# The adapter product with x stationary, and the first group's weights loaded and split ahead of it

### What is the reference?

```python
def _L0_cond_ref(x, weight, adapter_ids):
    return jnp.einsum('bij,bkj->bik', x, weight[adapter_ids])     # weight (16, 512, 512)
...
x = x + _L0_cond_ref(x, L0_cond_weight, itok_B_1_14)              # this is y
...
q, k, v = x Wq', x Wk', x Wv'          # 32 heads of q, 8 of k and v, DIM 128
q = rope(rmsnorm(q, q_norm_w), pos); k = rope(rmsnorm(k, k_norm_w), pos)
k_all = concat(k_cache[block_table], k); v_all = concat(v_cache[block_table], v)
probs = softmax(where(valid, q k_all' / sqrt(128), -1e30))
x = x + (probs v_all) Wo'
```

### What does the change do?

Group 0's weights are loaded like those of every group, by SyncE right behind x; GpSimd's two loads are gone, and the next loads wait for the adapter's gathers. The query weights of group 0 are split in four pieces of full width, all of the first group's splits standing ahead of y's in program order. The adapter product has xT stationary and 256 columns of the adapter moving. Its result is copied by ScalarE (first half) and VectorE (second half) to out_sb, turned by TensorE in two pairs, and split from there. The later turn and copies of y are gone. Warming products after x become eight instead of two.

```diff
@@ loads, SyncE and GpSimd
-            sp.wait_ge(adapter_loaded[0], 16)
-            sp.dma_start(w_raw[:, 0, :, QW // 2:QW], qkv_w_t[0, :, :, QW // 2:QW]).then_inc(wq_loaded[0], 16)
-
-            sp.wait_ge(wq_first_loaded, 16)
+            load_w(0)
+
+            for part in range(ADAPTER_PARTS):
+                sp.wait_ge(adapter_loaded[part], 16)
             load_w(1)
-            sp.wait_ge(wkv_loaded[1], 16)
             load_w(2)
...
-            pool.dma_start(w_raw[:, 0, :, QW:], qkv_w_t[0, :, :, QW:]).then_inc(wkv_first_loaded, 16)
-            pool.dma_start(w_raw[:, 0, :, 0:QW // 2], qkv_w_t[0, :, :, 0:QW // 2]).then_inc(wq_first_loaded, 16)
@@ ScalarE
-            def keep_y():
-                act.wait_ge(y_turned, 1)
-
-                act.wait_ge(tables_done, 2)
-                act.activation(out_sb[:, :], ps_scores[:, 0, :], ACT.Copy).then_inc(y_kept, 1)
-
-            def copy_y():
-
-                for i in range(2):
-                    act.wait_ge(yT_lo_done, i + 1)
-                    half = yT[:, i * HC // 2:(i + 1) * HC // 2, :].rearrange("p c s -> p (c s)")
-                    act.activation(half, ps_l0[i][:, 0:Y_HALF], ACT.Copy).then_inc(yT_done, 1)
...
+            for i in range(WKV_PIECES):
+                wkv_high(0, i)
             act.wait_ge(angles_done, 1)
...
+            for i in range(HC):
+                wq_high(0, i)
+            act.wait_ge(l0_done, 1)
+            act.activation(out_sb[:, 0:Y_HALF], ps_l0[0], ACT.Copy).then_inc(y_kept_act, 1)
             for i in range(2):
-
-                wkv_high(0, i)
-                act.wait_ge(l0_done, i + 1)
+                act.wait_ge(y_turned, i + 1)
                 half = yT_hi[:, i * HC // 2:(i + 1) * HC // 2, :].rearrange("p c s -> p (c s)")
-                act.activation(half, ps_l0[i][:, 0:Y_HALF], ACT.Copy).then_inc(yT_hi_done, 1)
-            for i in range(2 * HC - 2):
-                wq_high(0, i)
+                act.activation(half, ps_yT[i], ACT.Copy).then_inc(yT_hi_done, 1)
@@ VectorE
+            for i in range(WKV_PIECES):
+                wkv_low(0, i)
             dve.wait_ge(norms_loaded, 32)
...
+            wq_low(0, 0)
             rotation(0, rot_q)
             rotation(1, rot_k).then_inc(tables_done, 1)
+            wq_low(0, 1)
             make_mask()
+            wq_low(0, 2)
+            wq_low(0, 3)
+            dve.wait_ge(l0_done, 2)
+            dve.tensor_copy(out_sb[:, Y_HALF:], ps_l0[1]).then_inc(y_kept_dve, 1)
             for i in range(2):
-                wkv_low(0, i)
                 dve.wait_ge(yT_hi_done, i + 1)
                 half = slice(i * HC // 2, (i + 1) * HC // 2)
-                dve.tensor_tensor(yT_lo[:, half, :].rearrange("p c s -> p (c s)"), ps_l0[i][:, 0:Y_HALF],
+                dve.tensor_tensor(yT_lo[:, half, :].rearrange("p c s -> p (c s)"), ps_yT[i],
                                   yT_hi[:, half, :].rearrange("p c s -> p (c s)").bitcast(F32), ALU.subtract
                                   ).then_inc(yT_lo_done, 1)
-            for i in range(2 * HC - 2):
-                wq_low(0, i)
@@ TensorE
-            for i in range(2):
-                x_half = xT[:, i * HC // 2:(i + 1) * HC // 2, :].rearrange("p c s -> p (c s)")
-                pe.matmul(ps_l0[i][:, 0:Y_HALF], ident[:, :], x_half, start=True, stop=False)
+            for c in range(HC):
+                i, j = divmod(c, HC // 2)
+                pe.matmul(ps_l0[i][:, j * P:(j + 1) * P], xT[:, c, :], ident[:, :], start=(j == 0), stop=False)
             warm_up(WARM_AFTER_X, ps_pv)
             for part in range(ADAPTER_PARTS):
                 pe.wait_ge(adapter_loaded[part], 16)
-                for o in range(HC):
-                    i, j = divmod(o, HC // 2)
+                for i in range(2):
                     for c in range(part * CPA, (part + 1) * CPA):
-                        last = pe.matmul(ps_l0[i][:, j * SEQ:(j + 1) * SEQ], adapter_w[:, c, o * P:(o + 1) * P], xT[:, c, :],
-                                         start=False, stop=(c == HC - 1 and j == HC // 2 - 1))
-                    if part == ADAPTER_PARTS - 1 and j == HC // 2 - 1:
+                        last = pe.matmul(ps_l0[i], xT[:, c, :], adapter_w[:, c, i * Y_HALF:(i + 1) * Y_HALF],
+                                         start=False, stop=(c == HC - 1))
+                    if part == ADAPTER_PARTS - 1:
                         last.then_inc(l0_done, 1)
+
+            def turn_y(i):
+                pe.wait_ge((y_kept_act, y_kept_dve)[i], 1)
+                for j in range(HC // 2):
+                    c = i * HC // 2 + j
+                    last = pe.transpose(ps_yT[i][:, j * SEQ:(j + 1) * SEQ], out_sb[:, c * P:(c + 1) * P], ident[:, :])
+                last.then_inc(y_turned, 1)
+
+            for i in range(2):
+                turn_y(i)
...
-WARM_BEFORE_X, WARM_AFTER_X, WARM_BEFORE_SCORES = 8, 2, (3, 5)
+WARM_BEFORE_X, WARM_AFTER_X, WARM_BEFORE_SCORES = 8, 8, (3, 5)
```

More of the change, by code:

```diff
@@ L139, in wq_pieces @@
         def wq_pieces(g):
-            columns = [slice(j * HPP * DIM, (j + 1) * HPP * DIM) for j in range(2)] if g == 0 else [slice(0, QW)]
-            return [(c, part) for part in columns for c in range(HC)]
+            return [(c, slice(0, QW)) for c in range(HC)]
         def wq_before(g):
@@ L155, in wq_pool_before @@
             return wq_before(g) - wq_dve_before(g)
-        yT = sb("yT", [P, HC, SEQ])
         yT_hi = sb("yT_hi", [P, HC, SEQ], F32R)
@@ L202, in adapter_paged_attention @@
         angle, turns, rest, sin_t, cos_t = (sb(name, [P, HALF]) for name in ("angle", "turns", "rest", "sin_t", "cos_t"))
-        key_f = out_sb[:, 0:CACHED]
+        key_f = probs[:, 0, :, :].rearrange("p h k -> p (h k)")[:, 0:CACHED]
         exp_ahead = sb("exp_ahead", [P, 1])
@@ L233, in adapter_paged_attention @@
         ps_kn = ps_kv[:, KVW:KVW + SEQ]
-        ps_l0 = (ps_scores[:, 0, :], ps_scores[:, 1, :])
+        ps_l0 = (ps_scores[:, 0, 0:Y_HALF], ps_scores[:, 1, 0:Y_HALF])
+        ps_yT = (ps_turn[1][:, 0:Y_HALF], ps_turn[0][:, 0:Y_HALF])
         ints_loaded = sem("ints_loaded")
@@ L241, in adapter_paged_attention @@
         wkv_loaded = [sem(f"wkv_loaded{i}") for i in range(2)]
-        wkv_first_loaded = sem("wkv_first_loaded")
-        wq_first_loaded = sem("wq_first_loaded")
         wq_loaded = [sem(f"wq_loaded{i}") for i in range(2)]
@@ L259, in adapter_paged_attention @@
         l0_done = sem("l0_done")
-        yT_done = sem("yT_done")
         y_turned = sem("y_turned")
-        y_kept = sem("y_kept")
+        y_kept_act = sem("y_kept_act")
+        y_kept_dve = sem("y_kept_dve")
         yT_hi_done = sem("yT_hi_done")
@@ L557, in wq_high @@
                 c, columns = wq_pieces(g)[i]
-                if g == 0 and i == 0:
-                    act.wait_ge(wq_first_loaded, 16)
-                elif i == len(wq_pieces(g)) - HC:
+                if i == 0:
                     act.wait_ge(wq_loaded[g % 2], 16 * (g // 2 + 1))
@@ L568, in wkv_high @@
                 if j == 0:
[L569 to L572, removed]
+                    act.wait_ge(wkv_loaded[g % 2], 16 * (g // 2 + 1))
+                    if g > 0:
                         act.wait_ge(kv_done, g)
@@ L723, in step @@
                     square_k(m)
-                if m == 0:
-                    for i in range(2 * HC - 2, 2 * HC):
-                        wq_high(0, i)
                 if prev:
@@ L741, in step @@
                     exponent(n, 2)
-                if m == 0:
-                    copy_y()
                 if nxt:
@@ L763, in step @@
                     wkv_high(1, 0)
-                    keep_y()
                     queries_high(0, 1)
@@ L782, in table, with wq_low, wkv_low @@
                 dve.wait_ge(table_op, done[0])
+            def wq_low(g, i):
+                c, columns = wq_pieces(g)[i]
+                dve.wait_ge(wq_hi_done, wq_before(g) + i + 1)
+                dve.tensor_tensor(w_lo[:, c, columns], w_raw[:, g % 2, c, columns], w_hi[:, c, columns].bitcast(F32),
+                                  ALU.subtract).then_inc(wq_lo_dve, 1)
+            def wkv_low(g, j):
+                dve.wait_ge(wkv_hi_done, WKV_PIECES * g + j + 1)
+                piece = slice(j * CPP, (j + 1) * CPP)
+                dve.tensor_tensor(w_lo[:, piece, QW:], w_raw[:, g % 2, piece, QW:], w_hi[:, piece, QW:].bitcast(F32),
+                                  ALU.subtract).then_inc(wkv_lo_done, 1)
             dve.memset(warm[:, :], 1.0).then_inc(warm_made, 1)
@@ L829, in make_mask @@
                                   ).then_inc(tables_done, 1)
[L831 to L841, removed]
             def wo_low(g, h):
@@ L1009, in last_values @@
                 outputs_low(LAST)
-                dve.wait_ge(y_kept, 1)
+                dve.wait_ge(y_kept_act, 1)
+                dve.wait_ge(y_kept_dve, 1)
                 dve.wait_ge(out_done, GROUPS)
@@ L1125, in scores_high @@
```

(11 more changed lines are left out.)

### What does the profiler show before the change?

One profiled execution on the slowest core, in us unless ns is written; L12 is line 12 of the kernel. 1 busy time (PEld: TensorE's weight loads), 2 busy tenths in 40 slices (PEclk: granted clock), 3 DMA queues, 4 the chain that ended last, 5 costly groups with the idle time before them and its releaser, 6 DMA issues.

```text
span 188.2 us, 3018 instructions; the slowest of 8 cores (175.4 to 188.2 us)
## 1 busy us (share of the span) xinstructions
PE 173.7 (92%) x985; PEld 154.6 (82%) x985; DVE 141.1 (75%) x316; ACT 124.2 (66%) x328; POOL 138.7 (74%) x151
## 2 busy tenths in 40 slices
PE   6529988899998999999999999999999999999993
PEld 2229867778796899889988999899989998988891
DVE  2542899969999799787788778877887776578541
ACT  2302789369684968698678876887688755676440
POOL 3870179759998999988599959995999697862050
PEclk9856999678888888888888888888888888888888
DMA  2599979999995073569990576051004100320001
GB/s 45 88 298 329 317 211 258 328 311 330 271 240 199 0 251 112 198 195 250 322 323 31 188 207 166 0 164 59 3 2 139 84 0 3 110 115 0 3 0 56
DMA packets 12943, 29.19 MB, mean 155 GB/s; under 512 B 1024, under 2 KB 5632, under 8 KB 11904
## 3 DMA queue, kind: packets, MB, share of 16 engines
q1 hardware_dynamic: 10704, 22.55, 39.5%
q0 software_dynamic: 1792, 6.29, 11.1%
q10 hardware_dynamic: 432, 0.16, 0.5%
HBM read 27.69 MB, written 1.31 MB: 154 GB/s over the span
## 4 chain that ended last, share of the span: by engine, by line
PE 71%; DVE 11%; DMA 11%; POOL 2%; issue 1%; ACT 1%; DVEq 0%
PE ps_early L1207 5%; PE ps_early L1234 5%; PE ps_late L1169 5%; PE ps_early L1227 5%; DMA w_raw<-qkv_w_t 5%; PE ps_early L1228 5%; PE ps_late L1170 5%; PE ps_late L1171 5%; PE ps_out L1274 4%; PE ps_out L1278 4%; PE ps_out L1275 4%; DMA probs<-adapter_w_t,adapter_at 4%; DVE w_lo L834 4%; PE ps_scores L1153 4%; PE ps_scores L1140 4%; PE ps_scores L1145 4%
## 5 line engine op out<-in xcount | busy, mean ns | idle before, releaser
L415 POOL TENSOR_SCALAR probs<-probs,row_inv 128x640 f32<-128x640 f32 x32 | 36.3, 1133 | 6.7 <-DVE row_inv L866 6.5
L858 DVE CUSTOM_DVE_ANT_0 probs<-ps_scores,mask,rstd 128x640 f32<-128x640 f32 x28 | 24.7, 881 | 12.7 <-PE ps_scores L1153 12.4
L588 ACT ACTIVATE probs<-probs,lowest 128x640 f32<-128x640 f32 x32 | 26.6, 831 | 9.7 <-DVE lowest L858 9.7
L409 POOL TENSOR_TENSOR wo_lo<-wo_raw,wo_hi 128x512 fp32r<-128x512 f32 x16 | 20.5, 1290 | 15.8 <-ACT wo_hi L583 15.8
L1169 PE MATMUL ps_late<-w_lo,yT_hi 128*128 128x256 f32 x88 | 27.5, 312 | 2.2 <-DVE w_lo L834 1.9
L1171 PE MATMUL ps_late<-w_hi,yT_lo 128*128 128x256 f32 x88 | 26.7, 304 | 0.0
L1170 PE MATMUL ps_late<-w_hi,yT_hi 128*128 128x256 f32 x88 | 26.7, 304 | 0.0
L583 ACT ACTIVATE wo_hi<-wo_raw 128x512 fp32r<-128x512 f32 x32 | 18.9, 627 | 4.6 <-PE ps_out L1278 4.6
L1169 PEld LDWEIGHTS ps_late<-w_lo,yT_hi 128*128 128x128 f32 x88 | 19.2, 218 | 3.4 <-DVE w_lo L834 2.3
L565 ACT ACTIVATE w_hi<-w_raw 128x512 fp32r<-128x512 f32 (+1 forms) x36 | 18.6, 581 | 1.0 <-DMA w_raw<-qkv_w_t 1.0
L1171 PEld LDWEIGHTS ps_late<-w_hi,yT_lo 128*128 128x128 f32 x88 | 19.3, 219 | 0.0
(11 more groups left out here) (175 smaller groups left out, 489.8 us busy)
## 6 DMA issues: line engine op xcount, KB each, us to landing
wo_raw<-out_w_t SPq DMA_DIRECT2D x8, 1024.0 KB, 9.0
w_raw<-qkv_w_t SPq DMA_DIRECT2D x7, 1024.0 KB, 11.7
w_raw<-qkv_w_t SPq DMA_DIRECT2D x8, 512.0 KB, 8.4
w_raw<-qkv_w_t POOLq DMA_DIRECT2D x2, 512.0 KB, 8.9
kt_turned<-kt_raw SPq DMA_DIRECT2D x1, 1024.0 KB, 4.5
probs<-x_t SPq DMA_DIRECT2D x1, 256.0 KB, 5.7
out<-out_sb SPq DMA_DIRECT2D x2, 128.0 KB, 1.8
kv_raw<-kv_cache,kv_at POOLq DMA_INDIRECT x8, 8.4
```

The lines of the kernel that those rows point to most:

```text
L409: pool.tensor_tensor(wo_lo[:, h, :], wo_raw[:, g % 2, h, :], wo_hi[:, h, :].bitcast(F32), ALU.subtract).then_inc(wo_lo_pool, 1)
L415: pool.tensor_scalar(row, row, row_inv[:, n % 2, h:h + 1], 1.0, ALU.mult, ALU.mult).then_inc(normed, 1)
L588: act.activation(row, row, ACT.Exp, bias=lowest[:, n % 2, h:h + 1], scale=-1.0, accum_out=row_sum[:, n % 2, h:h + 1]).then_inc(exp_done, 1)
L858: dve.tensor_tensor_reduce(probs[:, s, h, :].rearrange("p (j k) -> p j k", j=2), score_banks(n, h)[:, :, 0:KHALF], mask[:, :].rearrange("p ...
```

### How fast was the old version?

| | |
|---|---|
| measured time, slowest core, median of 3 | 179.42 us |
| profiled execution, span of its slowest core (core 3) | 188.2 us |
| spans of the eight cores in it | 175.5, 176.8, 188.2, 188.2, 187.8, 188.1, 175.4, 176.6 us |
| busy share on core 3 | PE 92%, DVE 75%, ACT 66%, POOL 74% |
| granted clock, cores 0 and 3 | 0.990 and 0.830 |
| chain that ended last | PE 71%, DVE 11%, DMA 11% |

### What was predicted before the run?

TensorE was taken to bound the kernel from about 28 us, transfers and splits before that. Adapter at 12.9, product to 16.7, projections from 17.9 to 22.6 against 24.1 save 1.5 us: 179.4 becomes 177.9 us, range 176.5 to 179.7.

### Faster or slower?

New time over old: 1.027, so slower.

The kernel after takes 184.42 us (183.94 for its quickest run) against 179.5 us before: the ratio is 1.027, with a 95% interval of 1.0233 to 1.0306. It was forecast 1.5 us faster and became 4.9 us slower. One of the four runs took 195.0 us because two of its cores ran at a lower clock, and in the first three experiments cores 0 to 3 did so with every kernel, the one before too, so that there only the slowest span of cores 4 to 7 is compared.

A forecast was written before the change was run, and what follows sets the result against it.

The forecast's parts named there:

- room in the queues at the start: Start-up transfers: only 73 GB/s from 6 to 8 us against 328 later, so weights asked for at once would fit.
- the adapter 1.2 us later: Adapter landing on core 0: behind 1.5 MB of weights, 12.9 us in place of 11.7.
- The product: Adapter product on core 0: same columns, 3.8 us with eight warming products, ending at 16.7 us.
- The way of y from its ready first half to the first projection: Between product and projections: first half ready some 0.9 us before product end; copy, transposes and split take 2.1 us.
- the projections with their allowance: Group 0's query projections: 36 products at 0.12 us take 4.3 us, plus 0.4 for clock or waits, ending at 22.6.
- The way to slower: Start-up: weights share engines with adapter rows, adapter 4 us late, low-clock product, longer copy: about 181 us; slower chance 0.14.
- the quicker figure: Adapter product: core 3's 3.84 us rather than core 0's half-clock 5.47, to be kept by eight warming products.
- The wait for query weights between projections: Group 0's query projections: 1.5 to 2 us of TensorE waiting, to be removed.
- What lies behind group 0's query projection: Later stages, bound by TensorE: should start earlier by the same 1.5 us.

The follow-up runs named there:

- the first three experiments: New order of loads alone on the kernel before, 179.85 us; new product alone on the kernel before, 176.25 us; cached key/value gathers held back on the kernel after, 183.95 us.

### Why was the prediction wrong?

**The main cause: the weights asked for first delayed the adapter's rows, and everything of group 0 waits for those.** With the new order of loads alone put into the kernel before, the slowest of four cores took 179.85 us; with the kernel before, the slowest of the same four took 176.9. That is 2.95 us of the loss of 4.9 to 5.3. With the new product alone and the old loads they took 176.25 us. On one and the same core the first adapter part took 7.69 us with the old loads and 11.36 with the new.

**The step that failed: room in the queues at the start.** The prediction read 73 GB/s from 6 to 8 us against 328 later, took the difference for room, and put the adapter 1.2 us later, at 12.9 us. No row gives that 1.2 us: by the prediction's own figure the 1.5 MB could cost up to 4.6. The first part in fact started the product at 13.7 to 18.3 us instead of 11.3 to 12.9, 4.2 us later on average, and the second landed as late as 20.4 us. The low rate was in the main not for want of requests. With 1.5 MB queued at 2.3 us the rate from 6 to 8 us did rise, on core 0 from 73 to 140 GB/s, but from 4 to 6 us it fell from 93 to 74, and over the first 12 us core 0 moved 139 GB/s as before. Over eight cores the mean went from 129 to 144 GB/s, 0.17 MB in 12 us. The extra weights thus brought few extra bytes; that they took the places of the adapter's is the reading that fits, since the adapter's own transfer grew longer. The Trainium skill (DMA: Bandwidth & Descriptors, "Queues, rings and completion order") says that each DMA engine takes turns between the queues that have work, a packet at a time; the 7.69 us that became 11.36 with another stream queued agree with it. The same page's rules for kernel authors advise issuing a DMA early so that its setup overlaps with work; here that help was smaller than the delay to the transfer needed sooner, by 2.95 us.

**Term by term on core 0.** The adapter part was put at 12.9 us and came at 17.27, 4.4 us later. The product was put at 3.8 us and took 6.51, 2.7 us more. The way of y from its ready first half to the first projection was put at 2.1 us and took 2.2, and the projections with their allowance were put at 4.7 us and took 4.6. So the end of the projections came at 29.6 us and not at 22.6, and the adapter's arrival and the product's clock are the two terms that were mis-sized.

**The way to slower was named, but under-priced.** The prediction named weights sharing the engines with the adapter, 4 us late, a product at the low clock and the longer way of y, for about 181 us with a chance of 0.14. Its own terms give more: 11.7 and 4 us, 5.47 for the product, then 2.1 less 0.9, 4.3 and 0.4 end at 27.1 us, which is 3 us behind 24.1 and so about 182.4. It happened on most cores, and two things came on top:

- *Splits ahead of y.* In VectorE's order the splits of the query weights stand ahead of y's copy, and the weights now land together with the second adapter part (19.96 and 20.19 us on the slowest core). Its product ended at 22.18 us and y's second half was copied at 24.34. TensorE waited 1.87 us for it, and ran at granted clock 0.50, the lower of its two levels, from 26 to 28 us: group 0's projections took 6.1 us on this core and one other, against 4.6 to 4.9 on the remaining six. Putting the splits behind y brought the kernel from 184.0 to 183.1 us.
- *The clock of the product.* Eight warming products were said to keep the quicker figure, 3.8 us. They ended at 9.6 to 14.9 us, the adapter came 1.1 to 5.8 us later, and on six of eight cores the product took 5.2 to 6.5 us (granted clock 0.50 in it on core 0). Sixteen more, with y ahead of the splits as well, took another 1.1 us off, to 181.9 us, with 3.2 us left over the kernel before.

The kernel before had the half-clock product too (5.47 us on one core) and paid little for it, since its projections ended when the second half of the query weights did. Once the adapter is last, nothing hides behind the weights: each delay of y counts.

**What was right.** The wait for query weights between projections did go. The way through copy, turn and split was rightly sized where no split stood in it (22.79 to 25.02 us on core 0), though it took 3.15 us on the slowest core. What lies behind group 0's query projection moved one for one: 151.4 us to the end before, 151.2 to 151.9 after.

Holding the gathers of cached keys and values until the adapter had landed did not help (7.05 us above the kernel before): the product still started at 13.3 to 16.6 us, so those gathers are not the cause, and the cached rows became a wait of their own. How much of the delay is the 1 MB of query weights and how much the 0.5 MB of key and value weights was not tried, and why the last rows come in slowly (below) stays open.

### What carries over to other kernels?

A low transfer rate in the first microseconds is not free capacity: ask whether the rate is low for want of requests, and see what else lands in that window, before placing bulk loads ahead of the one that the first long chain needs. Order loads by when they are needed, the one that heads the chain first. Where work that depends on a late transfer stands ahead of the critical work in an engine's program order, that transfer becomes critical too.

### What did the runs show of the hardware?

- The start of a core's transfers was slow with and without 1.5 MB asked for at 2.3 us: over the first 12 us 111 to 145 GB/s without it and 114 to 172 with it (core 0: 139 and 139), then 293 to 322 without and 321 to 339 GB/s with, from 12 to 18 us.
- A transfer issued first does not finish first. On the slowest core the 1 MB of query weights, issued at 2.29 us, landed at 19.96 us, 0.2 us ahead of the second adapter part that was issued at 5.95 us.
- The last rows of two transfers did not fill the engines. With the cached rows held back, the adapter's and the query weights' moved 195 and then 70 GB/s in the windows from 14 to 18 us, where 347 GB/s had just been reached. In the kernel after, core 4 moved 170 and then 49 GB/s from 18 to 22 us, with DMA shares of 0.43 and 0.12.
